# Last pass of a graph network: loops of sixteen groups for four, block numbers loaded sixteen at a time, target numbers copied for four groups at once

## The edit

SyncE, GpSimd, ScalarE, VectorE and TensorE run loops of sixteen groups (LONG) for four in this pass. VectorE loads sixteen block numbers at the loop's head (four at a time in the groups behind the loop). ScalarE copies the target numbers of four groups (BATCH) with one instruction into one of two buffers; before it copied those of each group into one of four. GpSimd's and ScalarE's waits follow that.

```diff
--- before.py
+++ after.py
@@ -1760,7 +1760,7 @@
 
     pl, nb, d, hid, TW = c.pl, c.nb, c.d, c.hid, c.TW
     groups = pl.groups[1]
-    LOW = 2
+    LOW, BATCH, LONG = 2, 4, 16
     assert UNIT[1] == G
     with Scope(nc, "target") as s:
         msg = s.sb("msg", [P, 4, G, d])
@@ -1768,7 +1768,7 @@
         hot_t = s.sb("hot_t", [P, 2, G * P], bf16)
         hot = s.sb("hot", [P, 4, G, P])
         apart = s.sb("apart", [P, 2, G - LOW, P])
-        dest = s.sb("dest", [P, 4, G])
+        dest = s.sb("dest", [P, 2, BATCH * G])
         same = s.sb("same", [P, 2, G, nb], bf16)
         chosen = s.sb("chosen", [P, 2, G, nb])
         factor = s.sb("factor", [P, 2, G])
@@ -1783,6 +1783,10 @@
             "weight_ready sums_ready added")
         lines = c.src_rows.rearrange("(g r) e -> g (r e)", r=G)
 
+        def dest_of(at, j, ahead=0):
+            k = at.slot(BATCH, ahead) * G + j
+            return dest[:, at.slot(2 * BATCH, ahead) // BATCH, k:k + 1]
+
         with nc.Block() as block:
             @block.sync
             def _(sp):
@@ -1798,7 +1802,7 @@
                         wait(sp, sums_ready, at.g(1 - 4))
                         sp.dma_start(msg[:, q, :, :], target_rows(c.rows_d[0:pl.rows[1], :], at, T_META + hid, TW)).then_inc(msg_in[q], 16)
 
-                run_groups(sp, groups, 4, body)
+                run_groups(sp, groups, 4, body, unroll=LONG)
 
             @block.gpsimd
             def _(pool):
@@ -1806,32 +1810,39 @@
 
                 def body(at):
                     q = at.slot(4)
-                    pool.wait_ge(dest_ready, at.g(1))
+                    pool.wait_ge(dest_ready, at.uses(BATCH))
                     pool.wait_ge(weight_ready, at.g(1))
 
                     wait(pool, sums_ready, at.g(1 - 4))
                     pool.sem_inc(pool_step, 1)
                     for j in range(LOW):
-                        last = g_.tensor_scalar(hot[:, q, j, :], c.iota[:, :], dest[:, q, j:j + 1], weight[:, q, 0, j:j + 1],
+                        last = g_.tensor_scalar(hot[:, q, j, :], c.iota[:, :], dest_of(at, j), weight[:, q, 0, j:j + 1],
                                                 ALU.is_equal, ALU.mult)
                     last.then_inc(low_ready, 1)
 
-                run_groups(pool, groups, 0, body)
+                run_groups(pool, groups, 0, body, unroll=LONG)
 
             @block.scalar
             def _(act):
                 a = nc.scalar
 
+                def numbers(at, ahead):
+                    n = BATCH if at.groups is None else min(BATCH, groups - (at.u + ahead))
+
+                    wait(act, low_ready, at.g(ahead - BATCH))
+                    first = at.g(ahead) * G
+                    a.activation(dest[:, at.slot(2 * BATCH, ahead) // BATCH, 0:n * G], c.tmeta[:, bass.ds(first, n * G), T_DST],
+                                 ACT.Copy).then_inc(dest_ready, 1)
+                    act.wait_ge(dest_ready, at.uses(BATCH, ahead))
+
                 def distances(at, ahead):
-                    q = at.slot(4, ahead)
-
-                    wait(act, low_ready, at.g(ahead + 1 - 4))
+                    if (at.u + ahead) % BATCH == 0:
+                        numbers(at, ahead)
+
                     wait(act, high_ready, at.g(ahead + 1 - 2))
-                    a.activation(dest[:, q, :], c.tmeta[:, at.tiles(ahead), T_DST], ACT.Copy).then_inc(dest_ready, 1)
-                    act.wait_ge(dest_ready, at.g(ahead + 1))
                     for j in range(LOW, G):
                         last = a.activation(apart[:, at.slot(2, ahead), j - LOW, :], c.iota[:, :], ACT.Abs,
-                                            bias=dest[:, q, j:j + 1], scale=-1.0)
+                                            bias=dest_of(at, j, ahead), scale=-1.0)
                     last.then_inc(apart_ready, 1)
 
                 def body(at):
@@ -1848,12 +1859,12 @@
                                                 bias=weight[:, q, 0, j:j + 1], scale=weight[:, q, 1, j:j + 1])
                         last.then_inc(high_ready, 1)
 
-                run_groups(act, groups, 1, body)
+                run_groups(act, groups, 1, body, peel=BATCH, unroll=LONG)
 
             @block.vector
             def _(dve):
                 v = nc.vector
-                regs = [dve.alloc_register(f"dve_t_blk{j}") for j in range(UB)]
+                regs = [dve.alloc_register(f"dve_t_blk{j}") for j in range(LONG)]
                 blocks_row = c.iota_b[:, 0:nb].unsqueeze(1).to_broadcast([P, G, nb])
                 blocks = {}
 
@@ -1891,7 +1902,7 @@
                     dve.wait_ge(sums_ready, at.g(1))
 
                     wait(dve, added, at.g(0))
-                    total = c.acc[:, bass.ds(blocks[at.u % UB] * d, d)]
+                    total = c.acc[:, bass.ds(blocks[at.u % LONG] * d, d)]
                     v.tensor_tensor(total, total, ps_sum[at.slot(2)][:, 0:d], ALU.add).then_inc(added, 1)
 
                 def weights(at, ahead):
@@ -1908,10 +1919,11 @@
                         same_block(at, 3)
                     if at.has(5):
                         source_lookup(at, 5)
-                    if at.has(0) and at.u % UB == 0:
-                        dve.load(regs, c.blk[1][0:1, bass.ds(at.g(), UB)])
-                        for k, reg in enumerate(regs):
-                            blocks[k] = dve.snap(reg, min_val=0, max_val=nb - 1)
+                    if at.has(0) and (at.u % UB == 0 if at.groups is not None else at.u == FIRST):
+                        n = UB if at.groups is not None else LONG
+                        dve.load(regs[0:n], c.blk[1][0:1, bass.ds(at.g(), n)])
+                        for k, reg in enumerate(regs[0:n]):
+                            blocks[(at.u + k) % LONG] = dve.snap(reg, min_val=0, max_val=nb - 1)
                     if at.has(3):
                         choose(at, 3)
                     if at.has(0):
@@ -1920,7 +1932,7 @@
                         factors(at, 3)
                         weights(at, 3)
 
-                run_groups(dve, groups, 5, body)
+                run_groups(dve, groups, 5, body, unroll=LONG)
                 dve.wait_ge(added, groups)
 
             @block.tensor
@@ -1949,7 +1961,7 @@
                             last = t_.matmul(ps_sum[t][:, 0:d], hot[:, q, j, :], msg[:, q, j, :], start=(j == 0), stop=(j == G - 1))
                         last.then_inc(sums_ready, 1)
 
-                run_groups(pe, groups, 5, body)
+                run_groups(pe, groups, 5, body, unroll=LONG)
 
 
 def finish(nc, c):
```

## What the kernel has to compute

```python
edge_weight = sigmoid(h @ mlp_w2 + mlp_b2)[:, 0]
deg  = segment_sum(ew_f, col_f, num_segments=n)
dinv = where(deg > 0, rsqrt(deg), 0.0)
norm = dinv[row_f] * ew_f * dinv[col_f]
msg  = xt[row_f] * norm[:, None]
out  = segment_sum(msg, col_f, num_segments=n)   # the last pass
```

## The kernel as it stood

| what | value |
|---|---|
| time, median of 3 runs | 8489.23 us (8488.8 to 8491.29) |
| profiled execution | 8488.29 us, span 8486.5 us |
| GpSimd busy, whole span | 6113.6 us (72%) |
| PE busy, whole span | 5755.5 us (68%) |
| VectorE busy, whole span | 5380.3 us (63%) |
| ScalarE busy, whole span | 4049.5 us (48%) |

### Its profile

How to read it: one execution, slowest core, us unless ns; L and a number is a source line. 1 busy time by engine, 2 the same in 40 slices (tenths; PEclk the granted TensorE clock), 3 DMA queues, 4 the chain that set the end, 5 groups by cost and what they waited for, 6 DMA issues and landing times. The chain is left out here.

```text
span 8486.5 us, 205978 instructions
## 1 busy us (share of the span) xinstructions
PE 5755.5 (68%) x47384; PEld 4835.4 (57%) x47385; DVE 5380.3 (63%) x17135; ACT 4049.5 (48%) x12298; POOL 6113.6 (72%) x6748
## 2 busy tenths in 40 slices
PE   2777777777478887878864555554444578778887
PEld 2666666666366666666653444444444466657776
DVE  7666666666688888888875222222222477778888
ACT  4222222222377777777752222222222355558887
POOL 2777777777377777777762777777777766669998
PEclk9555555555699999999986555555555688989999
DMA  4222222222263333333340222222222233338887
GB/s 161 83 83 83 83 83 83 83 83 83 68 199 108 108 107 107 108 107 108 107 84 31 80 79 79 79 80 79 79 80 80 77 71 72 71 82 208 208 207 196
DMA packets 896744, 860.16 MB, mean 101 GB/s; under 512 B 351029, under 2 KB 750452, under 8 KB 896694
## 3 DMA queue, kind: packets, MB, share of 16 engines
q1 hardware_dynamic: 705928, 470.55, 21.7%
q0 software_dynamic: 184384, 386.29, 14.4%
q10 hardware_dynamic: 6382, 2.74, 0.1%
HBM read 529.46 MB, written 329.66 MB: 101 GB/s over the span
## 5 line engine op out<-in xcount | busy, mean ns | idle before, releaser
L1386 POOL DMA_INDIRECT rows_by_target<-send_msg,send_want x1660 | 1594.1, 960 | 651.7 <-issue 505.1
L1077 POOL DMA_INDIRECT layer_bt<-table_b,layer_row x1660 | 1567.4, 944 | 626.1 <-issue 488.7
L647 POOL DMA_INDIRECT rows_by_source<-sort_edge,sort_row_i x1612 | 1544.8, 958 | 644.4 <-issue 487.6
L1450 PE MATMUL send_ps_x<-lut_x,send_hot_t 128*128 x4980 | 871.5, 365 | 1034.4 <-ACT send_msg L1411 1022.5
L1450 PEld LDWEIGHTS send_ps_x<-lut_x,send_hot_t 128*128 128x128 bf16 x4980 | 648.5, 130 | 1213.1 <-issue 1142.7
L1430 DVE COPY send_msg<-send_ps_x 128x384 f32<-128x384 f32 x415 | 231.2, 557 | 1554.5 <-DMA rows_by_target<-send_msg,send_want 1554.5
L1236 PE MATMUL layer_ps_ag<-lut,layer_hot_t 128*128 x4980 | 840.2, 276 | 363.7 <-DVE layer_prod L1168 362.0
L1815 POOL TENSOR_SCALAR target_hot<-iota,target_dest,target_weight 128x128 f32<-128x128 f32 x902 | 777.3, 869 | 108.7 <-DVE target_weight L1903 102.2
L1403 ACT ACTIVATE send_hot_t<-send_ps_hot 128x512 bf16<-128x512 bf16 x415 | 247.8, 597 | 1192.2 <-PE send_ps_hot L999 1192.2
L1543 POOL TENSOR_SCALAR weights_hot<-iota,weights_row 128x128 bf16<-128x128 f32 x902 | 585.9, 663 | 293.5 <-DMA weights_row<-rows_by_target 286.8
L569 PE MATMUL sort_ps_attr<-ident,sort_raw 128*65 128x128 f32 x1612 | 414.7, 408 | 533.2 <-ACT sort_attr_t L615 524.2
(11 more groups left out here) (240 smaller groups left out, 13912.9 us busy)
## 6 DMA issues: line engine op xcount, KB each, us to landing
target_msg<-rows_by_target SPq DMA_DIRECT2D x451, 256.0 KB, 3.8
layer_row<-rows_by_source SPq DMA_DIRECT2D x415, 268.0 KB
weights_row<-rows_by_target SPq DMA_DIRECT2D x451, 136.0 KB, 2.6
target_line<-sources_by_target SPq DMA_DIRECT2D x451, 128.0 KB, 3.4
sort_raw<-edge_attr SPq DMA_DIRECT2D x402, 140.0 KB
rows_by_target<-fill_d SPq DMA_DIRECT2D x97, 392.0 KB, 12.6
layer_bt<-table_b,layer_row POOLq DMA_INDIRECT x1660
rows_by_target<-send_msg,send_want POOLq DMA_INDIRECT x1660, 2.4
```

What stands on the lines that cost most here:

```text
L647: nc.gpsimd.indirect_dma_start(c.rows_s[:, :], bass.IndirectOffsetOnAxis(row_i[:, q, 0, j:j + 1], 0), edge[:, q, j, :], None).then_inc(edg ...
L1077: nc.gpsimd.indirect_dma_start(bt[:, q, j, :], None, c.tab_b[0:pl.n, :], bass.IndirectOffsetOnAxis(row_i[:, q, j, DST:DST + 1], 0)).then_i ...
L1386: nc.gpsimd.indirect_dma_start(c.rows_d[:, :], bass.IndirectOffsetOnAxis(want[:, q, j:j + 1], 0), msg[:, q, j, :], None).then_inc(sent[q], 16)
L1450: last = t_.matmul(ps_x[t][:, j, 0:W], hot_t[:, t, j * P:(j + 1) * P], c.lut_x[:, bass.ds(blocks[j // UNIT[0]] * (3 * W) + k * W, W)], sta ...
```

## Forecast, written ahead of the run

The prediction took VectorE's once-per-loop pauses, with GpSimd waiting behind them, to bound the last pass: 1.894 to 1.78 us a group over 451 groups, 51 us less, so 8438 us, range 8418 to 8462.

## On the chip

The edit hardly moved the run time (-0.47%).

The changed kernel took 8449.51 us (8447.89 to 8452.13, 5 runs) against 8489.23 us (8487.65 to 8491.29, 5 runs): a ratio of 0.9953, 95% interval 0.9942 to 0.9964, or 39.7 us less. The forecast was 8438 us, 8418 to 8462. The profiled execution has a span of 8450.3 us.

A forecast was written before the change was run, and what follows sets the result against it.

The forecast's parts named there:

- VectorE's pauses once per loop set the pass: Last pass: GpSimd waits for VectorE's weights, 0.62 us once per four groups, late after VectorE's pauses; faster by over 0.2%: 0.91.
- VectorE's two pauses: VectorE's loop, last pass: 0.32 us at the turn, 0.34 us at the block-number load; once in sixteen groups after the change.
- check by GpSimd's waits: Last pass: three of four GpSimd waits for VectorE's weights taken away, 0.62 x 3/16 x 451 = 52 us.
- the sum of 51 us: Last pass: from 1.894 to 1.78 us a group, times 451 groups, 51 us less.
- VectorE needs at most 28.4 us for sixteen groups: VectorE, last pass: 16 x 1.67 + 0.32 (turn) + 1.4 (load, at most) = 28.4 us, 1.78 a group.
- ScalarE keeps the wait for its own last result, in front of the distances: ScalarE, last pass: loses three of four copies but keeps this wait, reaching about 1.74 us a group.
- GpSimd needs 1.742 us a group: GpSimd, last pass: two comparisons of 0.871 us each per group, plus part of one wait.
- longer loops make engines wait for code: Loop turns, last pass: assumed 5 us each, 27 turns take 135 us, kernel near 8573 us; slower by over 0.2%: 0.03.

## Afterwards

### Why the direction was right and the sum too large

**Main cause.** The pass had two limits of nearly the same length, 1.9 us a group each, and the change took both down. VectorE lost three of four turns of its loop; ScalarE lost three of four copies of target numbers, with the pause ahead of each. Neither alone pays: with VectorE's loop alone put back to four groups the kernel took 8491.45 us, with ScalarE's copies alone put back 8488.06 us, with VectorE's long loop alone added to the kernel before 8488.05 us, and before it was about 8490 us. Together they gave 8449.51 us.

**That VectorE's pauses once per loop set the pass, and the time falls: right, but half of the story.** The prediction worked its sum from VectorE's two pauses. It saw that ScalarE waits for nobody but itself and expected it to be relieved too, which it was, but it did not see that ScalarE's chain by itself held the pass at the old time. Its check by GpSimd's waits (three of four taken away, 52 us) failed, and its agreement with the sum of 51 us was no proof of it. After the change the wait came a quarter as often but lasted 1.85 us for 0.62: in 400 us it fell from 33.1 to 27.7 us, which is 0.157 to 0.125 us a group or 14 us for the pass. The rest shows on GpSimd as shorter comparisons, 847 ns for 871. With VectorE's long loop alone GpSimd's wait for weights fell to 6.0 us in 400, it waited 27.4 us for ScalarE's copies instead, and the kernel was no faster.

**That VectorE needs at most 28.4 us for sixteen groups: the step that failed.** It needs 28.86 us. The load was sized well: 1.4 us at most was forecast, and without any load in the loop the kernel took 8412.17 us, 37.3 us less, 1.38 us for each of 27 loads. The turn was sized too low, and this is most of the miss. The prediction gave it the 0.32 us of idle time that the trace showed for a loop of four; the loop of sixteen idles 0.48 us there, and the turn costs it about 0.66 us. (A group without a pause takes 1.676 us for 1.67, another 0.1 us in sixteen.) And a pause costs more than its idle time: inside the loop VectorE's instructions overlap, starting 0.27 us apart although each lasts 0.35, and each pause loses such an overlap. Before, 7.58 - 4 x 1.67 = 0.90 us of pauses stood where the idle times add up to 0.66; after, 28.86 - 16 x 1.676 = 2.04 where they add up to 1.75, so that 2.04 - 1.38 = 0.66 us belong to the turn. The run without loads shows the same directly: the two groups around a turn take 2.14 and 1.87 us for 1.68 each, 0.65 us more.

**That 51 us fall away: 39.7 measured.** Sixteen groups took 4 x 7.58 = 30.32 us and take 28.86, 1.46 us less, and 27 such loops make 39.4 us, close to what was measured. The prediction had 1.8 us for sixteen groups, and it multiplied its 0.114 us a group by all 451, of which 432 lie in the 27 full loops. In the two profiled executions these 432 groups took 36.9 us less and the whole pass 38.1; three turns of the kernel after took 29.4 to 30.1 us there.

**That ScalarE keeps the wait for its own last result, in front of the distances: wrong, and without effect.** Before, 0.16 to 0.20 us lay between Relu and copy; after, 0.03 us lie between Relu and distances. The pause belonged to the copy, so each copy taken away gave back about 0.4 us instead of 0.2, and ScalarE kept step with VectorE at 1.68 us a group, below the 1.74 forecast. In the kernel before, the copy reads from an address that depends on the loop's counter, and it waits for the Relu; after the change the distances wait for the Relu, and their addresses are fixed in the loop's body. That this makes the pause was not tried by itself.

**That GpSimd needs 1.742 us a group: wrong, and without effect.** In the changed kernel it did 25 comparisons in 21.07 us without a pause, 0.843 us each, 1.69 a group.

**That longer loops make engines wait for code, the way to the other side: did not happen.** VectorE's pause at the turn grew from 0.32 to 0.48 us, far from the 5 us that the prediction assumed for this case. The two instruction queues in the profile moved 23 and 33 packets in the whole kernel after, 20 and 30 before: six packets more, where an engine that fetched its loop again at each of 27 turns would have added 27 at least. The Trainium skill (Runtime: NRT & Kernel Launch, Instruction fetch mechanics) says that a taken branch has to fetch its target when that lies outside of the two pages held. By that rule these loops lay inside, and the six packets more agree with it.

**Loading sixteen block numbers at a time: no gain of its own.** With four numbers to a load in the long loop the kernel took 8451.9 us. A load costs 0.08 to 0.09 us for each number (0.34 us for four, 1.38 for sixteen), in one load or in four. The same section of the Trainium skill puts a register load from HBM at about 200 ns for each register. Here the numbers lie in memory on the chip, and the runs show less than half of that.

### What to carry to other kernels

When one engine shows a regular pause and another shows no wait but for itself, compare their lengths for a whole turn of the loop: two chains of equal length must be shortened in one change, and each tried alone will look useless. Take the price of a pause from the distance between the same instruction of two turns, not from the idle time beside it, and multiply only by the groups that run in the loop. A wait of a third engine for the first is a symptom and no second proof of the gain.

### What was not expected of the hardware

Loading four or sixteen registers from on-chip memory cost VectorE 0.08 to 0.09 us for each, and VectorE stood idle while it lasted: 1.27 us for sixteen. Without the loads the pass took 37.3 us less, nearly as much as the whole change brought. A turn of the loop cost VectorE about 0.66 us, of which the trace shows 0.48 us as idle time. The two limits agreed within the measurement: 8491.45 us with one relieved, 8488.05 with the other.
